# Another order of the instructions on every engine in a pipelined attention and feed-forward kernel

### Which function is being tuned?

```python
# 1. an RWKV block (time mixing by a scan, then a gated feed-forward), x is (4, 1024, 128)
x = layernorm(x + rwkv_block(x))
# 2. six layers of windowed attention and a gated feed-forward
y = x
for i in range(6):
    y = attn_layer(shift_tokens(y), Wqkv[i], ...) + y
    y = ffn_layer(shift_tokens(y), ...) + y
x = layernorm(x + y)

def shift_tokens(t):                  # the second half of the channels comes from the row before
    a, s = jnp.split(t, 2, -1)
    s = jnp.pad(s, ((0, 0), (1, 0), (0, 0)))[:, :-1]
    return jnp.concatenate([a, s], -1)

def attn_layer(x, Wqkv, qs, ksc, Wo):  # 16 heads of 64, window 32
    q, k, v = heads(x @ Wqkv)
    q, k = rotary(l2norm(q) * qs), rotary_inverse_scale(l2norm(k) * ksc)
    # each window of 32 rows sees itself and the window before, masked to distances 0..32
    return (softmax(8 * q @ k.T + mask) @ v) @ Wo

def ffn_layer(x, g, bln, W1, b1, W2, b2):   # 128 -> 2 x 341 -> 128
    a, gate = split(layernorm(x) * g + bln) @ W1 + b1
    return a * gelu(gate) @ W2 + b2
```

### What was edited?

The order of work in a step is rewritten on every engine. On TensorE all 128 score matmuls of a tile stand in one block, and the 128 matmuls of the values of the tile before follow at once; the second half of the q projection, the two transposes of k and the gate and linear matmuls now stand ahead of the scores. The mask matmuls of a tile are put at the end of the step before, ahead of the turned probabilities. The transposed input of the next tile comes right behind the transposed q. `shift_rows` now sends the last row of a tile to row 0 of the next tile as soon as the tile is there, and not with the next tile; the sums of x1's shift are counted by parity. On VectorE `gate_values` moves ahead of the maxima, `normalise_values` from the next step to this one, `add_ffn` from the next step (`s - 5`) to this one (`s - 4`), ahead of the second half of the q rotation. On ScalarE `affine` moves from the end of a step to between the two copies of turned k. On GpSimd the inverse norms of k go ahead of `low_part`.

```diff
...
 o_ready = [sem(f"o_ready{e}") for e in range(2)]
 wo_done = sem("wo_done")
 x_added = sem("x_added")
-x1_shifted = sem("x1_shifted")
+x1_shifted = [sem(f"x1_shifted{i}") for i in range(2)]
 f_stats = sem("f_stats")
 f_aggr = sem("f_aggr")
 f_var = sem("f_var")
...
     return 16 * sum(8 if t % NT == 0 else 10 for t in range(g % 2, g + 1, 2))
-def shifts(g):
-
-    return 16 * (2 * (g + 1) - (layer(g) + 1))
-
 def shifts_of_parity(g):
-    return 32 + 16 * sum(1 if t % NT == 0 else 2 for t in range(g % 2, g + 1, 2))
+    return 16 * sum(1 if t % NT == 0 else 2 for t in range(g % 2, g + 1, 2))
 def rotate(eng, dst, src, g, n):
...
         def shift_rows(rows, t, count):
+
             b = t % NT
-            sp.dma_start(rows[1:, b, 2, :], rows[:P - 1, b, 0, :]).then_inc(count, 16)
-            if b:
-                sp.dma_start(rows[0:1, b, 2, :], rows[P - 1:, b - 1, 0, :]).then_inc(count, 16)
+            sp.dma_start(rows[1:, b, 2, :], rows[:P - 1, b, 0, :]).then_inc(count[t % 2], 16)
+            if b + 1 < NT:
+                sp.dma_start(rows[0:1, b + 1, 2, :], rows[P - 1:, b, 0, :]).then_inc(count[(t + 1) % 2], 16)
         sp.wait_ge(layer_loaded, 64)
         load_rest(sp, 1)
         sp.wait_ge(halo_zero, 1)
         for s in STEPS:
-            if tile(s - 3):
-                wait_tile(sp, x_added, s - 3)
-                shift_rows(x1, s - 3, x1_shifted)
-            if tile(s - 4) and s - 4 < LAST:
-                wait_tile(sp, f_added, s - 4)
-                shift_rows(x_tok, s - 4, x_shifted[(s - 4) % 2])
-                if (s - 4) % NT == NT - 1 and layer(s - 4) + 2 < DEPTH:
-                    load_rest(sp, layer(s - 4) + 2)
+            if tile(s - 5) and (s - 5) % NT == NT - 1 and layer(s - 5) + 2 < DEPTH:
+                wait_tile(sp, f_added, s - 5)
+                load_rest(sp, layer(s - 5) + 2)
             if tile(s) and layer(s) + 1 < DEPTH and s % NT <= 2:
                 if s % NT == 0:
                     load_scales(sp, layer(s) + 1)
                 load_third(sp, layer(s) + 1, s % NT)
+            if tile(s - 4) and s - 4 < LAST:
+                wait_tile(sp, f_added, s - 4)
+                shift_rows(x_tok, s - 4, x_shifted)
+            if tile(s - 3):
+                wait_tile(sp, x_added, s - 3)
+                shift_rows(x1, s - 3, x1_shifted)
             if tile(s):
                 place_values(s)
             if tile(s - 5) and s - 5 >= LAST:
...
         nc.gpsimd.memset(v_win[:, :, 0], 0.0).then_inc(halo_zero, 1)
         for s in STEPS:
-            if tile(s - 1):
-                rotate_k(s - 1)
             if tile(s - 4):
                 rstd_of(pool, fmv, fve, frs, 1, f_aggr, f_var, f_rstd, s - 4 + 1)
             if tile(s - 1):
                 inverse_norms(s - 1, 0)
+            if tile(s):
+                inverse_norms(s, 1)
             if tile(s) and layer(s) + 1 < DEPTH and s % NT >= 2:
                 low_part(pool, layer(s) + 1, s % NT - 2)
             if tile(s):
-                inverse_norms(s, 1)
-            if tile(s - 5) and s - 5 >= LAST:
-                t = s - 5 - LAST
+                rotate_k(s)
+            if tile(s - 4) and s - 4 >= LAST:
+                t = s - 4 - LAST
                 rstd_of(pool, zmv[:, t], zve[:, t], zrs[:, t], 1, z_aggr, z_var, z_rstd, t + 1)
     @block.scalar
...
         for s in STEPS:
             if tile(s - 1):
+                read_k(s - 1, 0)
+            if tile(s - 4):
+                affine(s - 4)
+            if tile(s - 1):
                 read_k(s - 1, 1)
+            if tile(s - 4):
+                gelu(s - 4)
             if tile(s) and layer(s) + 1 < DEPTH and 1 <= s % NT <= 3:
                 high_part(act, layer(s) + 1, s % NT - 1)
-            if tile(s - 4):
-                gelu(s - 4)
-            if tile(s):
+            if tile(s):
+                square_q(s, 0)
                 square_q(s, 1)
-                square_q(s, 0)
             if tile(s - 1):
                 exponentials(s - 1)
             if tile(s):
                 read_q(s, 0)
                 copy_v(s, 0)
                 read_q(s, 1)
+                copy_v(s, 1)
             if tile(s - 1):
                 read_probs(s - 1, 0)
-            if tile(s):
-                copy_v(s, 1)
-            if tile(s - 1):
                 read_probs(s - 1, 1)
-            if tile(s):
-                read_k(s, 0)
             if tile(s + 1):
                 copy_k(s + 1, 0)
                 copy_k(s + 1, 1)
-            if tile(s - 3):
-                affine(s - 3)
     @block.vector
     def _(dve):
...
             return x1[:, f % NT, 1:3, :].rearrange("p a c -> p (a c)")
         def statistics(f):
-            dve.wait_ge(x1_shifted, shifts(f))
+            dve.wait_ge(x1_shifted[f % 2], shifts_of_parity(f))
             layer_norm_stats(dve, [shifted_x1(f)], fst, fmv, f_stats, f_aggr, f + 1)
         def normalise(f):
...
         for s in STEPS:
-            if tile(s - 6) and s - 6 >= LAST:
-                final_norm(s - 6 - LAST)
-            if tile(s - 3):
-                normalise_values(s - 3, 1)
-                normalise_values(s - 3, 0)
-            if tile(s - 5):
-                add_ffn(s - 5)
-                if s - 5 >= LAST:
-                    final_sum(s - 5 - LAST)
+            if tile(s - 5) and s - 5 >= LAST:
+                final_norm(s - 5 - LAST)
             if tile(s - 3):
                 read_values(s - 3, 1)
+            if tile(s - 1):
+                squared_norms(s - 1, 0)
+            if tile(s):
+                split_input(s)
             if tile(s - 4):
                 statistics(s - 4)
-            if tile(s - 1):
-                squared_norms(s - 1, 0)
-            if tile(s):
-                split_input(s)
+            if tile(s - 2):
+                sums(s - 2)
             if tile(s - 4):
                 normalise(s - 4)
             if tile(s) and layer(s) + 1 < DEPTH and 2 <= s % NT <= 3:
...
                     i = scale_table(nc.vector, layer(s) + 1, 2 * (s % NT - 2) + c)
                 if s % NT == 3:
                     i.then_inc(tab_ready, 1)
-            if tile(s - 2):
-                sums(s - 2)
             if tile(s):
                 squared_norms(s, 1)
+            if tile(s):
                 if s % NT == 0:
                     dve.wait_ge(tab_ready, layer(s) + 1)
                 rotate_q(s, 0)
             if tile(s - 3):
                 read_values(s - 3, 0)
+            if tile(s - 4):
+                gate_values(s - 4)
             if tile(s - 1):
                 maxima(s - 1)
                 offsets(s - 1)
             if tile(s):
                 scale_k(s)
-                rotate_q(s, 1)
+            if tile(s - 2):
+                normalise_values(s - 2, 0)
             if tile(s - 3):
                 add_attention(s - 3)
+            if tile(s - 2):
+                normalise_values(s - 2, 1)
             if tile(s - 4):
-                gate_values(s - 4)
+                add_ffn(s - 4)
+                if s - 4 >= LAST:
+                    final_sum(s - 4 - LAST)
+            if tile(s):
+                rotate_q(s, 1)
     @block.tensor
     def _(pe):
...
             wait_last(pe, (tp_read[h], g - 1), (tq_read[h], g))
             turn(h, [[rot_k[:, 0, cols(i)]] for i in pairs_of(h)], tk_done[h])
-        def values(a, part):
-            if part == 0:
-                pe.wait_ge(v_placed[a % 2], v_moves(a))
-                wait_last(pe, (to_read[0], a - 1), (tk_read[0], a + 1))
-                wait_last(pe, (tk_read[1], a + 1))
-            wait_tile(pe, tp_read[part // 2], a)
-            for i in range(2 * part, 2 * part + 2):
+        def values(a):
+            pe.wait_ge(v_placed[a % 2], v_moves(a))
+            wait_last(pe, (to_read[0], a - 1), (tk_read[0], a + 1))
+            wait_last(pe, (tk_read[1], a + 1))
+            for h in range(2):
+                wait_tile(pe, tp_read[h], a)
+            for i in range(PAIRS):
                 for w in range(NW):
                     for e in range(2):
                         rows, q = slice(e * DH, (e + 1) * DH), slice(w * WIN, (w + 1) * WIN)
                         last = nc.tensor.matmul(turn_ps[e][q, i * DH:(i + 1) * DH], pT[rows, i, q],
                                                 v_win[rows, a % 2, w, i, :], start=True, stop=True, skip_group_check=True)
-            if part == 3:
-                last.then_inc(av_done, 1)
+            last.then_inc(av_done, 1)
         def turn_values(a, h):
             for e in range(2):
...
             wait_tile(pe, (q_squared[0], q_rotated[1])[h], g)
             project(g, 2, h)
-        def scores(s, part):
+        def masks(s):
+            wait_tile(pe, exp_ready, s - 1)
+            for h in range(2):
+                nc.tensor.matmul(sim[:, h, :], id_b[:], mask_sb[:, int(s % NT == 0), :], start=True, stop=False,
+                                 skip_group_check=True)
+
+        def scores(s):
```

(74 more changed lines are left out.)

### What does the profiler show before the change?

One profiled execution on the slowest core, in us unless ns is written; L12 is line 12 of the kernel. 1 busy time (PEld: TensorE's weight loads), 2 busy tenths in 40 slices (PEclk: granted clock), 3 DMA queues, 4 the chain that ended last, 5 costly groups with the idle time before them and its releaser, 6 DMA issues.

```text
span 677.8 us, 25992 instructions; the slowest of 8 cores (672.0 to 677.8 us)
## 1 busy us (share of the span) xinstructions
PE 575.8 (85%) x10661; PEld 456.0 (67%) x10661; DVE 508.5 (75%) x1033; ACT 506.7 (75%) x1121; POOL 486.7 (72%) x309
## 2 busy tenths in 40 slices
PE   3127267899999989999999999999999999999773
PEld 1015145678777767777787787777777777777672
DVE  6987247888788867788787788887887777878543
ACT  2512138778899986999988999889999888888720
POOL 1574277988778886788887788877899778777301
PEclk9757678899999999999999999999999999999976
DMA  7210133322243362423423333524334221222200
GB/s 183 92 31 1 39 97 82 87 74 54 72 98 98 99 132 60 107 74 98 111 65 75 95 93 99 134 67 100 100 91 125 60 69 44 56 62 68 71 8 14
DMA packets 46506, 53.95 MB, mean 80 GB/s; under 512 B 15797, under 2 KB 27957, under 8 KB 46389
## 3 DMA queue, kind: packets, MB, share of 16 engines
q1 hardware_dynamic: 45141, 51.62, 29.9%
q10 hardware_dynamic: 1248, 0.66, 0.5%
HBM read 19.30 MB, written 0.33 MB: 29 GB/s over the span
## 4 chain that ended last, share of the span: by engine, by line
PE 69%; POOL 6%; issue 5%; DVE 3%; ACT 3%; DMA 1%; POOLq 0%; SPq 0%; DVEq 0%; ACTq 0%
PE bank L1093 18%; PE bank L1038 16%; PE bank L1136 8%; PE bank L1148 8%; PE sim L1125 6%; PE bank L1073 6%; PE bank L1164 3%; POOL rn L745 2%; PE sim L1116 2%; ACT prob L843 1%; PE bank L1143 1%; PE bank L1175 1%; POOL rot_k L687 1%; POOL rot_k L683 1%; DMA x_tok<-x_tok 1%
## 5 line engine op out<-in xcount | busy, mean ns | idle before, releaser
L745 POOL TENSOR_TENSOR rn<-ss,neghalf 128x16 f32<-128x16 f32 x60 | 174.5, 2908 | 42.3 <-DVE ss L886 41.2
L843 ACT ACTIVATE prob<-sim,off,qsc 128x64 f32<-128x64 f32 x480 | 145.5, 442 | 2.5 <-DVE off L910 2.2
L683 POOL TENSOR_TENSOR rot_k<-k_tok,tab 128x1024 f32<-128x1024 f32 x30 | 71.1, 2370 | 55.2 <-DVE k_tok L896 55.2
L884 DVE TENSOR_REDUCE ss<-sq 128x16 f32<-128x1024 f32 x60 | 73.2, 1219 | 45.7 <-ACT sq L807 45.7
L1093 PE MATMUL bank<-w_hi,xs_hi 128*128 128x512 f32 x180 | 86.3, 480 | 8.6 <-DVE rot_q L687 4.4
L687 POOL TENSOR_TENSOR rot_k<-k_tok,tab 128x512 f32<-128x512 f32 x60 | 75.5, 1281 | 0.0
L1093 PE MATMUL bank<-w_hi,xs_lo 128*128 128x512 f32 x180 | 72.7, 404 | 0.0
L755 POOL TENSOR_TENSOR rot_k<-rot_k 128x1024 f32<-128x1024 f32 x30 | 71.0, 2367 | 2.4
L1093 PE MATMUL bank<-w_lo,xs_hi 128*128 128x512 f32 x180 | 72.6, 403 | 0.0
L1038 PE MATMUL bank<-turn_sb,rot_q 128*128 128x128 f32 x480 | 65.8, 284 | 0.6 <-DVE oT L931 0.6
L1136 PE MATMUL bank<-wo_sb,oT 128*128 128x128 f32 x480 | 63.0, 285 | 1.9 <-issue 1.9
(11 more groups left out here) (146 smaller groups left out, 1302.2 us busy)
## 6 DMA issues: line engine op xcount, KB each, us to landing
v_win<-v_tok SPq DMA_DIRECT2D x180, 128.0 KB, 2.8
w_whole<-wqkv SPq DMA_DIRECT2D x18, 512.0 KB, 4.0
v_win<-v_tok SPq DMA_DIRECT2D x108, 64.0 KB, 2.1
wo_sb<-wo SPq DMA_DIRECT2D x6, 512.0 KB, 5.1
w_sb<-w SPq DMA_DIRECT2D x6, 384.0 KB, 5.4
w_sb<-w2b SPq DMA_DIRECT2D x6, 192.0 KB, 5.4
x<-x SPq DMA_DIRECT2D x30, 31.8 KB
x_tok<-x_tok SPq DMA_DIRECT2D x25, 31.8 KB
```

Of the source, the lines that this page charges most:

```text
L683: eng.tensor_tensor(heads(dst[:, 0, :]), heads(src), tab[:, b, n, t, :].unsqueeze(1).to_broadcast([P, m, DH]), ALU.mult)
L745: nc.gpsimd.tensor_tensor(rn[:, w, :], ss[:, w, :], neghalf[:], ALU.pow).then_inc(rn_ready[w], 1)
L843: i = nc.scalar.activation(prob[:, h, :], sim[:, h % 2, (h // 2) * KEYS:(h // 2 + 1) * KEYS], ACT.Exp, bias=off[:, h:h + 1], scale=qsc[:, ...
L884: nc.vector.tensor_reduce(ss[:, w, :], heads(sq[:]), AX, ALU.add).then_inc(ss_ready[w], 1)
```

### What were the times without the change?

| | before |
|---|---|
| median of 3 runs | 685.94 us (678.76 to 686.13) |
| profiled execution, span of its slowest core | 677.8 us (cores 672.0 to 677.8) |
| busy share: PE, DVE, ACT, POOL | 85%, 75%, 75%, 72% |
| stretch 400 to 500 us, busy: PE, DVE, ACT, POOL | 97.02, 80.98, 90.89, 83.93 us |
| granted TensorE clock in that stretch | 1.00 |
| stretch 640 to 678 us, busy: PE, DVE, ACT, POOL | 21.66, 15.48, 7.17, 5.09 us |
| shares of the chain that ended last: PE, POOL, issue | 69%, 6%, 5% |

### What happened to the run time?

Run time went up by 11.3%.

The changed kernel takes 758.29 us (755.18 to 763.5) against 686.04 us for the kernel before (medians of four runs each): a ratio of 1.113, 95% interval 1.106 to 1.120. All eight cores are alike (741.8 to 753.4 us in the profiled execution), but the mean granted clock of TensorE fell from about 0.94 to 0.90.

A forecast was written before the change was run, and what follows sets the result against it. TensorE was taken as the bound, at about 18.2 us a step. Savings of 1.1 us less 0.4 of new waits, over 29 even steps 20 us, plus 2 us of shorter drain, took 686 to 664 us, range 646 to 685.

The forecast's parts named there:

- The bound: From 400 to 500 us TensorE bounds the kernel, busy 97.02 of 100 us at clock 1.00; ScalarE second at 90.89.
- The savings: On TensorE's path, transpose idle, switches into small matmuls and turned-q waits save about 1.1 us a step, 0.7 net.
- The input transpose's part: TensorE's idle before the input transpose, 0.45 us a step, shrinks as the last row is sent a tile earlier.
- Six entries into small blocks become one, so I estimate 0.5 us a step: TensorE's switches from other work into small matmuls, and their weight-load waits, become fewer, saving 0.5 us a step.
- New waits at the probabilities and the q rotation: Less time for exponentials, q's second-half rotation behind the feed-forward sum, and bunched transposes awaiting ScalarE's copies cost 0.4 us a step.
- The strongest way to the other side: Ring of scores, maximum, exponentials, copies, k, gelu, gate becomes the bound: 18.7 us a step, 700 us; slower by over 2%: 0.12.

### Why was the prediction wrong?

The forecast was 664 us, from 22 us saved. Measured were 758.29 us, 11% more than 686.04.

**The main cause is TensorE's instruction supply.** The change puts 128 score matmuls and 128 value matmuls into one run. With the weight loads that is 512 instructions in about 3 us. Instructions come in blocks of 256 (86 transfers of 16 KB for the whole kernel). Each of the 26 stops inside scores, values and output projection from 200 to 600 us ended 2.2 to 3.0 us after such a transfer started. Where two ends of blocks fell into the run, TensorE resumed at the second one 3.7 to 4.3 us after the first: at 303.69 and 308.02 us, 450.87 and 454.53, 202.26 and 206.47. It ran dry in every step, for 2.7 us a step on the mean. In 12 of 19 steps some microseconds at the lower clock, 1.2 GHz, followed, which cost another 1.2 us a step on the mean. Together that is 3.9 us on a step that is otherwise about 17.1 us. Three results carry this. With the run of scores and values alone put into the kernel before, the same stops came, 33.9 us in its values from 200 to 600 us against none (the kernel took 801.99 us, a part of it by a longer wait of ScalarE for the q projection). With the output projection moved between scores and values, and VectorE's add of the attention with it, the kernel took 710.65 us and two thirds of the loss were gone. With three quarters of the small matmuls replaced by a few large ones in both kernels, the changed order took 710.08 us and the old one 746.6 us, with no stops inside the small matmuls of either: the loss was gone. Most of that lead comes from the replacement itself, which costs the old order about 1.1 us a step more.

**The bound, right.** The forecast said that TensorE sets the length of a step, and it did. It is the reason why its stops go into the time.

**The savings, right in direction, one part wrong.** Net of new waits 0.7 us a step were forecast to go, 1.1 us less 0.4. A step of the changed kernel less its stops and slower clock is 17.1 us against 18.2 before. With the output projection between scores and values, four steps without any stop took 17.44 to 18.31 us, 17.85 on the mean. So the rest of the change is worth between some 0.4 and 1.1 us a step; its parts were not measured one by one. The input transpose's part, forecast at 0.45 us, was over-estimated: its idle went from 9.6 us in 22 steps to 5.3 us in 19, which is 0.16 us a step. With the row sent ahead the transpose still waits for the tile's main shift.

**"Six entries into small blocks become one, so I estimate 0.5 us a step": the step that failed.** It priced the entries that go and put nothing on the run that comes, 256 small matmuls one behind the other. What that left out measured 2.7 us of stops and 1.2 us of slower clock a step. The old order never had 256 instructions of small matmuls together; large ones lay between, and the supply kept up but for one time from 200 to 600 us.

**New waits at the probabilities and the q rotation, not seen as a cost.** The forecast set down 0.4 us a step for them. No wait of TensorE for the exponentials is among the longest from 200 to 600 us; the 17.1 us include what there is.

**The strongest way to the other side, the wrong one.** The forecast named a ring through maximum, exponentials, copies and gate, with 18.7 us a step and 700 us. The changed kernel does not run into it. Other engines can bind one order further: with the small matmuls split into blocks by large ones again and all else as changed, steps without any stop were 19.6 us, and the kernel took 734.48 us. That it is the forecast's ring was not shown.

**The sign could be read in the old profile.** Its list of waits has one row that the forecast passed over, and its timeline shows the place, inside the output projection, between 32 and 96 value matmuls (L1136 is the output projection, "issue" a wait that nothing in the profile ended):

```profile
PE bank L1136 <- issue: 1.9, 1, 1.9
```

```profile
249.94 1.27 PE L1136 MATMUL bank<-wo_sb,oT 128*128 128x128 f32 x9
...
253.10 1.71 PE L1136 MATMUL bank<-wo_sb,oT 128*128 128x128 f32 x7 [1.90 <-issue]
```

A stop between two matmuls of one group, with no semaphore there, in the densest part of the step, followed by a clock of 0.66 from 253 to 258 us. An instruction transfer had started 2.7 us before its end, at 250.41. That step took 21.48 us and not 18.28.

What stays open is why the next block's transfer does not start earlier. Before the two longest stops of the changed kernel, 4.0 and 4.4 us, it was not slow but started late, 1.5 and 1.9 us after TensorE had run dry, against 0.3 us at the stop that ended at 308.02. From its start to the end of the stop it took 2.5 and 2.6 us, as with the rest. What held it back is open too. How much the clock alone costs was worked out from windows and not tried by a run of its own.

### What carries over to other kernels?

Count instructions and not only busy time when small matmuls are gathered: here 256 of TensorE's instructions took 3.7 to 4.3 us from one block to the next when it ran dry, and a run that needed 1.5 us for them stopped. Large matmuls between the small ones gave the supply time. An idle time inside a block of equal instructions, put down to nothing, at a place that moves by a constant from one round to the next, is a sign of it; divide the instruction queue's bytes by its transfers to find the grid, and see whether each stop ends a fixed time after a transfer of that queue starts. After a loss, take stops and clock off the step before blaming an order: what was left here was no longer than before.

### What did the hardware show that was not expected?

- TensorE's instructions come in blocks of 256. Between two block ends inside a dense run, work resumed 3.7 to 4.3 us apart (303.69 to 308.02 us, 450.87 to 454.53 us), while the instructions of a block of small matmuls need 1.5 us. The transfer for the second started 1.2 to 1.9 us after the first had resumed, and took 0.9 to 1.4 us.
- The granted clock fell to 0.50 for the 4 us that followed 4 us with TensorE busy for 1.30, so stops of 1.03 and 2.72 us also made the next output projection 3.78 us long in place of 2.05. After a stop of 2.35 us in another step the clock stayed at 1.00.
- Small matmuls of one window do not cost a quarter of those of four. In the kernel before, 32 scores over four windows hold TensorE for 0.39 us (208.09 to 208.48 us), and with the other windows left out the eight of the first alone for 0.35 us (199.96 to 200.31 us).
